# Scores of layers 1 and 2 from separate queries and keys, one head on each half of the array's rows

## Chip, cores and metric

The kernel runs on the 8 cores of one Trainium2 chip, each with its own 64 of the 512 samples and no exchange between them. The metric is the device time of the slowest core, in microseconds, as the median of several executions.

## What is computed

Three layers of multi-head attention over 40 fields, two heads of 64, each with a residual projection, ReLU and layer norm, and a logistic read-out:

```python
q, k, v = (heads(Wq), heads(Wk), heads(Wv))              # 2 heads of 64
att = softmax(einsum('bhfd,bhgd->bhfg', q, k) / sqrt(64))
o = relu(einsum('bhfg,bhgd->bhfd', att, v) + x @ Wr.T)
h = (o - mu) * rsqrt(var + 1e-5) * lnw + lnb             # the next layer's x
y = sigmoid(h.reshape(B, 40 * 128) @ Wf.T + bf)
```

Layer 0 has 64 input features, layers 1 and 2 have 128. Everything is float32 at the interface.

## The kernel before

A core's samples are cut into 22 tiles of three samples (P = 120 tokens), and these into six streams of 3, 4, 4, 4, 4 and 3 tiles. A unit k is one stream in one layer; k runs from 0 to 17, and layer(k) = k // 6. Products are made of float16 parts: each operand is split into a high part, copied by ScalarE, and a low part, the difference, mostly by VectorE; a product is then hi*hi + hi*lo + lo*hi.

The order of work is written out by hand for each engine: begin(), slot(k) for k = 6 to 15, and end(). Units overlap. In slot(k) TensorE does scores(k), project_keys(k+1), attend(k-2), transpose_input(k+2), transpose_probs(k-1) and project_values(k-1); VectorE and ScalarE have lists of their own, and semaphores join the four.

- **Score weights.** For each layer and head the 128 x 128 matrix that joins Wk and Wq is made once (affine_weights, copy_qk on ScalarE, scores_weights on TensorE) and kept as a_hi and a_lo.
- **Keys.** project_keys(k, h) gives y = A_h x for each head in its bank of y_ps; copy_y_hi (L534, ScalarE) and copy_y_lo (L789, VectorE) split it.
- **Queries.** The queries' side of a score is x itself. spread(k) (L510, ScalarE) copies x_hi and x_lo of a unit into q_hi and q_lo, where each sample's 40 columns have 80 zero columns on either side (step P = 120). A window of 128 columns of it, the stationary operand, puts a sample's 40 rows in the right place of the tile and zeros in the others.
- **Scores.** scores(k) (L1198) makes, for each sample, one matmul a part with both heads' 80 columns moving, on all 128 rows: 36 matmuls for four tiles in layers 1 and 2, 27 for three.
- **Softmax.** maxima (L797) and shift (L803) on VectorE, exp on ScalarE, sums and inverses on VectorE, normalise (L384, GpSimd) to the probabilities P, transpose_probs (L1210, TensorE), copy_pt_hi (L565, ScalarE), copy_pt_lo (L832, VectorE), attend (L1229, TensorE).
- **The next layer's input.** apply_norm (GpSimd) gives normed, transpose_input (L1099, TensorE) writes xt_ps, copy_x_hi (L498, ScalarE) and copy_x_lo (L771, VectorE) split it.

PSUM is full: two banks each for y_ps, vr_ps and pt_ps, one for s_ps, and one for xt_ps, in which the layers' weights (w_ps) are made as well.

Of the kernel before, what the change touches and what calls it, by code (L numbers as in the profile page):

```python
# [35 lines left out]

W_SCALE = 64.0
P_SCALE = 64.0
S_SCALE = 1.0 / HD ** 0.5 / W_SCALE


def build(nc, x, w0_qk, w0_vr, w12, ln, read_out, out):
# [7 lines left out]
    with ctx:  # L50
# [22 lines left out]
        affine = sb("affine", [D, LAYERS - 1, D])  # L73
        w_qk = sb("w_qk", [D, 2, D])
        a_hi = sb("a_hi", [D, LAYERS, H, D], f16)
# [50 lines left out]
        pt_ps = pb("pt_ps", 2)  # L126
        s_ps, xt_ps = pb("s_ps"), pb("xt_ps")
        w_ps = xt_ps

# [22 lines left out]
        affine_built = sem("affine_built")  # L152
        qk_copied = sem("qk_copied")
        layer_weights_ready = sem("layer_weights_ready")
# [107 lines left out]

        def q_window(buf, k, n):

            at = PAD + n * P - n % SPT * F
            return buf[:, k % PAD_BUFS, at:at + WIDE]

# [211 lines left out]
        def _(act):  # L479
# [20 lines left out]
            def spread(k):  # L500

                if k == 0:
                    act.wait_ge(q_hi_zeroed, 1)
                if k == STREAMS:
                    act.wait_ge(q_lo_zeroed, PAD_BUFS)
# [3 lines left out]
                for buf, q in ((x0, q_hi),) if layer(k) == 0 else ((x_hi, q_hi), (x_lo, q_lo)):  # L509
                    ins = act.activation(q_columns(q, k), by_sample(x_columns(buf, k), tiles(k) * SPT), ACT.Copy)  # L510
                ins.then_inc(q_done, 1)
# [12 lines left out]

            def copy_qk(l):
                act.wait_ge(layer_weights_ready, l)
                act.activation(w_qk[:].rearrange("p n d -> p (n d)"), w_ps[:, 0:2 * D], ACT.Copy).then_inc(qk_copied, 1)
# [77 lines left out]
            def begin():  # L605
# [12 lines left out]
                copy_x_hi(3)  # L618
                copy_qk(1)
                vr_weights_high(1)  # L620
# [8 lines left out]
                copy_pt_hi(0, 1)  # L629
                a_high(1)  # L630
                spread(3)
# [9 lines left out]
                copy_pt_hi(1, 1)  # L641
                copy_qk(2)
                vr_weights_high(2)
# [13 lines left out]
                copy_y_hi(5, 0)  # L657
                a_high(2)
                add_eps(1)
# [9 lines left out]
                copy_v_hi(3)  # L669
                spread(6)  # L670
                copy_y_hi(6, 0)
# [10 lines left out]
            def slot(k):  # L682
                copy_v_hi(k - 2)
                spread(k + 1)
                copy_y_hi(k + 1, 0)
                copy_y_hi(k + 1, 1)
                add_eps(k - 3)
                if not last_layer(k - 3):
                    negate_means(k - 3)
                exp(k)  # L690
                relu(k - 2, 0)
                relu(k - 2, 1)
                copy_x_hi(k + 2)
                copy_pt_hi(k - 1, 0)
                copy_pt_hi(k - 1, 1)

            def end():
                copy_v_hi(14)
                sum_weighed(12)
                spread(17)  # L700
                copy_y_hi(17, 0)
# [42 lines left out]
        def _(dve):  # L744
# [29 lines left out]
            def a_low(l):  # L774
                dve.wait_ge(a_hi_done, l + 1)
                dve.scalar_tensor_tensor(a_lo[:, l, :, :], a_view(l), W_SCALE, a_hi[:, l, :, :], ALU.mult, ALU.subtract)\
                    .then_inc(a_lo_done, 1)
# [7 lines left out]
            def copy_y_lo(k, first, end):  # L785

                cols = tiles(k) * P
                dve.wait_ge(y_hi_copied, H * k + end)
                dve.tensor_tensor(y_lo[:, first:end, 0:cols],  # L789
                                  y_ps[:].rearrange("p (h c) -> p h c", h=H)[:, first:end, 0:cols],  # L790
                                  y_hi[:, first:end, 0:cols], ALU.subtract).then_inc(y_lo_copied, end - first)

            def maxima(k):
                th = tiles(k) * H
                scores = s_ps[0:P, 0:th * F].rearrange("p (a f) -> p a f", f=F)
                dve.wait_ge(scores_ready, k + 1)
                dve.tensor_reduce(smax[:, 0:th], scores, AX.X, ALU.max).then_inc(max_done, 1)  # L797

            def shift(k):
                th = tiles(k) * H  # L800
                scores = s_ps[0:P, 0:th * F].rearrange("p (a f) -> p a f", f=F)
                dve.wait_ge(max_done, k + 1)
                dve.tensor_tensor(shifted[:, 0:th, :], scores,  # L803
                                  smax[:, 0:th].rearrange("p (a b) -> p a b", b=1).to_broadcast([P, th, F]),
                                  ALU.subtract).then_inc(shift_done, 1)

# [249 lines left out]
        def _(pe):  # L1056
# [14 lines left out]
            def affine_weights(l):  # L1071

                pe.wait_ge(w12_loaded[l - 1], 16)
                pe.wait_ge(affine_built, 2 * l)
                pe.wait_ge(a_lo_done, l)
                w = w12_in[:, l - 1, :, :]
                for n in (Q, K):
                    pe.matmul(w_ps[:, n * D:(n + 1) * D], w[:, n, :], affine[:, l - 1, :], start=True, stop=True)
                pe.matmul(w_ps[:, 2 * D:4 * D], affine[:, l - 1, :], w[:, V:R + 1, :].rearrange("p n d -> p (n d)"),
                          start=True, stop=True).then_inc(layer_weights_ready, 1)  # L1080

            def scores_weights(l):
                pe.wait_ge(qk_copied, l)

                pe.wait_ge(vr_lo_done, l + 1)
                for h in range(H):
                    rows = slice(h * HD, (h + 1) * HD)
                    if h > 0:

                        pe.wait_ge(a_ready, H * l + h)  # L1090
                    pe.matmul(a_view(l)[:, h, :], w_qk[rows, K, :], w_qk[rows, Q, :], start=True, stop=True)\
                        .then_inc(a_ready, 1)

            def transpose_input(k):
                pe.wait_ge(normed_done, k - STREAMS + 1)
                if k == STREAMS:
                    pe.wait_ge(a_lo_done, LAYERS)
                for t in range(tiles(k)):
# [82 lines left out]
            def scores(k):  # L1181
                pe.wait_ge(y_hi_copied, H * (k + 1))
                pe.wait_ge(y_lo_copied, H * (k + 1))
                pe.wait_ge(q_done, k + 1)
                if exists(k - 1):
                    pe.wait_ge(shift_done, k)
                for t in range(tiles(k)):
                    for s in range(SPT):
                        n = t * SPT + s
                        hi, lo = (y[:, :, n * F:(n + 1) * F] for y in (y_hi, y_lo))  # L1190
                        if layer(k) == 0:
                            xs = q_window(q_hi, k, n)
                            parts = ((xs, hi), (xs, lo))
                        else:
                            x_h, x_l = q_window(q_hi, k, n), q_window(q_lo, k, n)
                            parts = ((x_h, hi), (x_h, lo), (x_l, hi))
                        for m, (xs, y) in enumerate(parts):
                            ins = pe.matmul(s_ps[:, t * H * F:(t + 1) * H * F], xs, y,  # L1198
                                            start=(s == 0 and m == 0), stop=(s == SPT - 1 and m == len(parts) - 1))
                ins.then_inc(scores_ready, 1)  # L1200
# [33 lines left out]
            def begin():  # L1234
# [15 lines left out]
                transpose_probs(0, 0)  # L1250
                scores_weights(1)
                transpose_probs(0, 1)
# [22 lines left out]
                project_keys(5, 0)  # L1275
                scores_weights(2)
# [4 lines left out]
                transpose_input(6)  # L1281
                transpose_probs(3, 0)
                transpose_probs(3, 1)
                project_values(3, 0)
                project_values(3, 1)
# [11 lines left out]
            def slot(k):  # L1297
# [95 lines left out]
```

## Time and profile before

| | |
|---|---|
| median of 3 executions | 112.5 us (112.29 to 113.0) |
| the profiled execution | 112.23 us |
| its span, first to last instruction of the slowest core | 110.5 us (all cores 109.6 to 110.5) |
| TensorE, matmuls | 99.9 us (90%), 1416 instructions |
| TensorE, weight loads | 81.2 us (73%) |
| VectorE | 103.8 us (94%), 351 instructions |
| ScalarE | 94.1 us (85%), 257 instructions |
| GpSimd | 86.4 us (78%), 146 instructions |
| granted TensorE clock, mean of a core | 0.982 to 0.990 |

The spans of the cores lie within 1%. A matmul's record runs to a modelled end, well after the next one has started; its rate is read from the distance between starts. In the profile PE is TensorE, PEld its weight loads, DVE is VectorE, ACT is ScalarE, POOL is GpSimd.

### The profile page before, as it was taken

The page shows a single profiled execution, that of the slowest core. Times are in us where ns is not written, and L with a number is a line of the kernel's source. Part 1 is how long each engine was busy: PE and PEld are TensorE (multiplying, and loading weights), DVE is VectorE, ACT ScalarE, POOL GpSimd, SP SyncE. Part 2 cuts the span into 40 slices and gives each one's busy share as a digit, 9 for nine tenths or more (in the row PEclk, how much of TensorE's full clock was granted, in tenths as well). Part 3 has the DMA queues.
Part 4 walks back from the last instruction along what each step waited for, and adds up shares of the span by engine and source line. Part 5 has one row for each costly group of instructions (what it writes and reads, how often), then busy time and mean ns, then how long its engine had stood idle before and what let it go on. Part 6 is the DMA issues. An engine that isn't in the chain of part 4 may idle for free. (4 is left out here: it accounts for less than half of the span.)

```text
span 110.5 us, 4021 instructions; the slowest of 8 cores (109.6 to 110.5 us)
## 1 busy us (share of the span) xinstructions
PE 99.9 (90%) x1416; PEld 81.2 (73%) x1416; DVE 103.8 (94%) x351; ACT 94.1 (85%) x257; POOL 86.4 (78%) x146
## 2 busy tenths in 40 slices
PE   5899799999899999999999999999999999996700
PEld 1337577887778797879798989797888897974600
DVE  5785989999999999999999999999999999999992
ACT  4655999999899899989898898998999887859950
POOL 6950399599999999999687999798999747569770
PEclk9999999999999999999999999999999999999996
DMA  3789100000000000000000000000000000000000
GB/s 84 90 183 328 34 0 6 3 9 0 3 0 6 0 0 6 0 6 0 0 9 3 0 6 0 0 6 0 0 6 0 9 0 3 9 0 0 0 0 0
DMA packets 1408, 2.23 MB, mean 20 GB/s; under 512 B 309, under 2 KB 1005, under 8 KB 1389
## 3 DMA queue, kind: packets, MB, share of 16 engines
q1 hardware_dynamic: 1309, 1.90, 7.2%
q8 instruction: 11, 0.18, 0.7%
q10 hardware_dynamic: 80, 0.09, 0.2%
q14 instruction: 8, 0.07, 0.2%
HBM read 1.99 MB, written 0.00 MB: 18 GB/s over the span
## 5 line engine op out<-in xcount | busy, mean ns | idle before, releaser
L384 POOL TENSOR_TENSOR probs<-expd,rsum_own 120x480 f32<-120x480 f32 (+1 forms) x36 | 32.5, 925 | 1.5 <-POOL rsum_own L372 0.2
L534 ACT ACTIVATE y_hi<-y_ps 128x480 f16<-128x480 f32 (+1 forms) x36 | 18.9, 538 | 4.9 <-PE s_ps L1198 2.3
L395 POOL TENSOR_TENSOR rstd<-var_eps,minus_half 120x4 f32<-120x4 f32 (+1 forms) x18 | 17.2, 958 | 6.4 <-ACT var_eps L594 6.2
L1198 PE MATMUL s_ps<-y_hi,q_hi 128*128 128x80 f16 x198 | 21.4, 205 | 0.8 <-DVE y_lo L789 0.8
L1198 PE MATMUL s_ps<-y_lo,q_hi 128*128 128x80 f16 x198 | 21.4, 205 | 0.0
L401 POOL TENSOR_SCALAR normed<-o_sb,neg_mean,rstd 120x128 f32<-120x128 f32 x44 | 19.3, 453 | 2.1 <-POOL rstd L395 2.1
L832 DVE TENSOR_TENSOR pt_lo<-pt_ps,pt_hi 120x480 f16<-120x480 f32 (+3 forms) x25 | 19.8, 806 | 0.3 <-ACT pt_hi L565 0.2
L1198 PEld LDWEIGHTS s_ps<-y_hi,q_hi 128*128 128x128 f16 x198 | 18.7, 102 | 1.8 <-ACT y_hi L534 1.2
L1198 PEld LDWEIGHTS s_ps<-y_lo,q_hi 128*128 128x128 f16 x198 | 18.6, 102 | 0.4 <-issue 0.2
L789 DVE TENSOR_TENSOR y_lo<-y_ps,y_hi 128x480 f16<-128x480 f32 (+1 forms) x32 | 18.2, 603 | 0.3 <-ACT y_hi L534 0.2
L565 ACT ACTIVATE pt_hi<-pt_ps 120x480 f16<-120x480 f32 (+1 forms) x36 | 17.8, 554 | 0.2 <-PE pt_ps L1210 0.2
L1210 PE MATMUL pt_ps<-ident,probs 120*120 120x120 f32 x132 | 17.4, 268 | 0.5 <-DVE pt_lo L832 0.3
L1210 PEld LDWEIGHTS pt_ps<-ident,probs 120*120 120x120 f32 x132 | 14.1, 137 | 1.6 <-POOL probs L384 1.2
L1198 PE MATMUL s_ps<-y_hi,q_lo 128*128 128x80 f16 x132 | 15.3, 202 | 0.0
L837 DVE BATCH_NORM_STATS2 stats<-o_sb 120x6 f32<-120x128 f32 x66 | 14.6, 275 | 0.0
L1229 PE MATMUL vr_ps<-v_hi,pt_hi 120*128 120x64 f16 x126 | 13.0, 193 | 0.4 <-DVE pt_lo L832 0.4
L1229 PEld LDWEIGHTS vr_ps<-v_hi,pt_hi 120*128 120x128 f16 x126 | 11.3, 98 | 2.6 <-issue 1.2
L1198 PEld LDWEIGHTS s_ps<-y_hi,q_lo 128*128 128x128 f16 x132 | 13.2, 100 | 0.0
L1229 PE MATMUL vr_ps<-v_hi,pt_lo 120*128 120x64 f16 x126 | 13.0, 193 | 0.0
L1229 PE MATMUL vr_ps<-v_lo,pt_hi 120*128 120x64 f16 x126 | 13.0, 193 | 0.0
L1229 PEld LDWEIGHTS vr_ps<-v_lo,pt_hi 120*128 120x128 f16 x126 | 11.2, 98 | 1.2
L1165 PE MATMUL vr_ps<-vr_hi,x_hi 128*128 128x256 f16 x41 | 11.2, 273 | 0.3 <-ACT o_sb L580 0.2
(137 smaller groups left out, 300.5 us busy)
## 6 DMA issues: line engine op xcount, KB each, us to landing
w_in<-in_w SPq DMA_DIRECT2D x2, 256.0 KB, 6.8
x_t<-in_x SPq DMA_DIRECT2D x1, 420.0 KB, 7.4
x_t<-in_x SPq DMA_DIRECT2D x2, 120.0 KB, 4.8
x_t<-in_x SPq DMA_DIRECT2D x1, 240.0 KB, 6.4
read_out_in<-in_read_out SPq DMA_DIRECT2D x1, 180.5 KB, 7.5
w_qk_in<-in_w_qk SPq DMA_DIRECT2D x1, 128.0 KB, 2.5
w_vr_in<-in_w_vr SPq DMA_DIRECT2D x1, 128.0 KB, 5.7
x_t<-in_x ACTq DMA_DIRECT2D x1, 90.0 KB, 2.7
```

The costliest lines, as they stand in the source:

```text
L384: pool.tensor_tensor(probs[:, half * TILES:half * TILES + nt, :, :], expd[:, k % 2, own, :].rearrange("p a (s f) -> p a s f", s=1).to_broa ...
L395: pool.tensor_tensor(rstd[:, k % NORM_BUFS, 0:nt], var_eps[:, k % 2, 0:nt], minus_half[:, 0:nt], ALU.pow).then_inc(rstd_done, 1)
L401: ins = pool.tensor_scalar(normed[:, stream(k), t, :], o_sb[:, k % 2, t, :], neg_mean[:, k % 2, t:t + 1], rstd[:, k % NORM_BUFS, t:t + 1], ...
L534: act.activation(y_hi[:, h, 0:cols], y_ps[:, h * 512:h * 512 + cols], ACT.Copy).then_inc(y_hi_copied, 1)
L565: act.activation(pt_hi[:, k % 2, half * nt:(half + 1) * nt, 0:P], pt_view(k)[:, half, :, :], ACT.Copy)\
L789: dve.tensor_tensor(y_lo[:, first:end, 0:cols], y_ps[:].rearrange("p (h c) -> p h c", h=H)[:, first:end, 0:cols], y_hi[:, first:end, 0:col ...
L832: dve.tensor_tensor(lo, pt_view(k)[:, first:end, :, :], hi, ALU.subtract).then_inc(pt_lo_copied, end - first)
L837: ins = dve.bn_stats(stats[:, k % 2, t, :], o_sb[:, k % 2, t, :])
L1165: ins = pe.matmul(vr_banks(k)[:, t * 2 * D:(t + 1) * 2 * D], xs, w, start=(t % 2 == 0 and m == 0), stop=(m == len(parts) - 1), skip_group_ ...
L1198: ins = pe.matmul(s_ps[:, t * H * F:(t + 1) * H * F], xs, y, start=(s == 0 and m == 0), stop=(s == SPT - 1 and m == len(parts) - 1))
L1210: ins = pe.transpose(pt_view(k)[:, half, a, :], probs[:, half * TILES + a, :, :].rearrange("p s f -> p (s f)"), ident[0:P, 0:P])
L1229: ins = pe.matmul(vr_banks(k)[:, at:at + HD], p[:, k % 2, a, :], v[:, k % V_BUFS, t, d], start=False, stop=True, skip_group_check=True)
```

## The change

In layers 1 and 2 the score matrix is no longer made. a_hi and a_lo now hold Wq and Wk with the layer norm's affine part folded in (scaled by QK_SCALE = 8 each), so project_keys(k, 0) gives the queries of both heads on 128 rows and project_keys(k, 1) the keys. The scores of head h use rows 64h to 64h + 63 alone: for each sample and part there are two matmuls of 40 columns in place of one of 80, one for each head, into two different banks of s_ps. The queries are copied from y_ps straight into the padded q_hi by ScalarE and q_lo by VectorE; spread is gone for these layers. copy_qk and scores_weights are gone, and affine_weights makes Wq and Wk in one product. s_ps takes two banks, so xt_ps has none of its own and uses y_ps; for that, the input transposes of unit k+2 wait for y_lo of the queries of unit k+1 and stand behind transpose_probs(k-1) on TensorE, and ScalarE copies x_hi(k+2) between the two halves of pt_hi(k-1). Layer 0 keeps its matrices and its 128-row scores.

```diff
+QK_SCALE = W_SCALE ** 0.5
...
-        s_ps, xt_ps = pb("s_ps"), pb("xt_ps")
-        w_ps = xt_ps
+        s_ps = pb("s_ps", H)
+        xt_ps = y_ps
+        w_ps = s_ps[:, 512:1024]
...
+        def scores_view(k):
+            nt = tiles(k)
+            if layer(k) == 0:
+                return s_ps[0:P, 0:nt * H * F].rearrange("p (a f) -> p a f", f=F)
+            return s_ps[0:P, :].rearrange("p (h c) -> p h c", h=H)[:, :, 0:nt * F].rearrange("p h (t f) -> p h t f", f=F)
...
             def a_high(l):
-                act.wait_ge(a_ready, H * (l + 1))
-                act.activation(a_hi[:, l, :, :], a_view(l), ACT.Copy, scale=W_SCALE).then_inc(a_hi_done, 1)
+                if l == 0:
+                    act.wait_ge(a_ready, H)
+                else:
+                    act.wait_ge(layer_weights_ready, l)
+                act.activation(a_hi[:, l, :, :], a_view(l), ACT.Copy, scale=W_SCALE if l == 0 else QK_SCALE).then_inc(a_hi_done, 1)
...
             def copy_y_hi(k, h):
                 cols = tiles(k) * P
                 act.wait_ge(y_ready, H * k + h + 1)
+                if layer(k) > 0 and h == 0:
+                    act.wait_ge(scores_ready, k - PAD_BUFS + 1)
+                    act.activation(q_columns(q_hi, k), by_sample(y_ps[:, 0:cols], tiles(k) * SPT), ACT.Copy).then_inc(y_hi_copied, 1)
+                    return
...
             def slot(k):                       # ScalarE
                 copy_v_hi(k - 2)
-                spread(k + 1)
                 copy_y_hi(k + 1, 0)
...
+                copy_pt_hi(k - 1, 0)
                 copy_x_hi(k + 2)
-                copy_pt_hi(k - 1, 0)
                 copy_pt_hi(k - 1, 1)
...
                 dve.wait_ge(y_hi_copied, H * k + end)
+                if layer(k) > 0 and first == 0:
+                    dve.tensor_tensor(q_columns(q_lo, k), by_sample(y_ps[:, 0:cols], tiles(k) * SPT), q_columns(q_hi, k),
+                                      ALU.subtract).then_inc(y_lo_copied, 1)
+                    return
...
             def transpose_input(k):
                 pe.wait_ge(normed_done, k - STREAMS + 1)
-                if k == STREAMS:
-                    pe.wait_ge(a_lo_done, LAYERS)
+                pe.wait_ge(y_lo_copied, H * k if k == STREAMS else H * (k - 1) + 1)
...
-                            x_h, x_l = q_window(q_hi, k, n), q_window(q_lo, k, n)
-                            parts = ((x_h, hi), (x_h, lo), (x_l, hi))
...
+                        for m, (q, y) in enumerate(((q_hi, y_hi), (q_hi, y_lo), (q_lo, y_hi))):
+                            for h in range(H):
+                                rows = slice(h * HD, (h + 1) * HD)
+                                at = h * 512 + t * F
+                                ins = pe.matmul(s_ps[:, at:at + F], q_window(q, k, n, rows), y[rows, 1, keys],
+                                                start=(s == 0 and m == 0), stop=(s == SPT - 1 and m == 2))
...
             def slot(k):                       # TensorE
...
-                transpose_input(k + 2)
                 transpose_probs(k - 1, 0)
                 transpose_probs(k - 1, 1)
+                transpose_input(k + 2)
```

In begin() the same moves are made for unit 6 alone; transpose_input(7) stays ahead of transpose_probs(4).

## Rows read from the trace of the kernel before

**Rows 1.** Busy us and (instructions) of PE, PEld, DVE, ACT, POOL by stretch

```profile
16.00:36.00 20.00, 19.35 (x282) 16.11 (x281) 19.95 (x67) 19.38 (x55) 17.95 (x28) 1.00 0.02 4
36.00:92.00 56.00, 55.94 (x873) 48.22 (x872) 55.94 (x176) 51.50 (x137) 47.90 (x82) 1.00 0.01 2
...
98.00:110.00 12.00, 5.58 (x76) 4.18 (x74) 9.92 (x58) 7.75 (x31) 7.36 (x10) 0.93 0.00 0
```

**Rows 2.** TensorE in order of time, one slot: start us, us recorded

```profile
51.85 0.20 PE L1198 MATMUL s_ps<-y_hi,q_hi 128*128 128x80 f16 x1
...
53.10 0.20 PE L1198 MATMUL s_ps<-y_hi,q_lo 128*128 128x80 f16 x1
...
55.06 0.51 PE L1099 MATMUL xt_ps<-ident,normed 120*128 120x120 f32 x3
55.40 0.98 PE L1210 MATMUL pt_ps<-ident,probs 120*120 120x120 f32 x8
...
57.53 0.20 PE L1198 MATMUL s_ps<-y_hi,q_hi 128*128 128x80 f16 x1
```

**Rows 3.** VectorE in order of time, the same slot

```profile
53.09 0.68 DVE L822 SCALAR_TENSOR_TENSOR v_lo<-vr_ps,v_hi 120x512 f16<-120x512 f32 x1
...
54.68 1.21 DVE L789 TENSOR_TENSOR y_lo<-y_ps,y_hi 128x480 f16<-128x480 f32 x2
...
57.09 0.48 DVE L771 TENSOR_TENSOR x_lo<-xt_ps,x_hi 127x360 f16<-127x360 f32 x1
...
58.70 0.68 DVE L822 SCALAR_TENSOR_TENSOR v_lo<-vr_ps,v_hi 120x512 f16<-120x512 f32 x1
```

**Rows 4.** Groups of instructions, shapes apart: xcount, busy us, mean ns, idle before

```profile
L510 ACT ACTIVATE q_hi<-x_hi 128x480 f16<-128x480 f16 x8 | 4.8, 599 | 0.4 <-DVE x_lo L771 0.2
L510 ACT ACTIVATE q_lo<-x_lo 128x480 f16<-128x480 f16 x8 | 4.7, 591 | 0.0
L498 ACT ACTIVATE x_hi<-xt_ps 127x480 f16<-127x480 f32 x8 | 4.6, 578 | 0.0
```

**Rows 5.** Two halves of the rows, and 22 columns: order of time, min/median/max ns, group

```profile
3.31 0.58 PE L1068 MATMUL vr_ps<-w_qk_in 64*128 64x128 f32 x2 [0.57 <-DMA w_qk_in<-in_w_qk]
...
3.31 0.29 PEld L1068 LDWEIGHTS vr_ps<-w_qk_in 64*128 64x128 f32 x2 [1.47 <-DMA w_qk_in<-in_w_qk]
...
L1068 PE MATMUL vr_ps<-w_qk_in x4: 417/497/577, 3.3 to 3.7; 64*128 64x128 f32 x4
...
104.56 0.21 PE L1346 MATMUL s_ps<-neg_wfb_sum,in_sample 120*3 120x22 f32 x2
...
L1346 PE MATMUL s_ps<-neg_wfb_sum,in_sample 120*3 120x22 f32 x2 | 0.2, 182 | 0.0
```

**Rows 6.** TensorE around the score weights of layer 2, in order of time

```profile
26.55 0.32 PE L1133 MATMUL y_ps<-x,a_lo 128*128 128x360 f16 x1
26.79 1.03 PE L1091 MATMUL xt_ps<-w_qk 64*128 64x128 f32 x4
27.75 0.33 PE L1133 MATMUL y_ps<-x,a_hi 128*128 128x360 f16 x1
27.91 0.32 PE L1133 MATMUL y_ps<-x,a_lo 128*128 128x360 f16 x1
...
28.97 0.19 PE L1229 MATMUL vr_ps<-v_hi,pt_hi 120*128 120x64 f16 x1 [0.39 <-DVE pt_lo L832]
...
29.29 0.19 PE L1229 MATMUL vr_ps<-v_hi,pt_lo 120*128 120x64 f16 x1
...
28.94 0.10 PEld L1229 LDWEIGHTS vr_ps<-v_hi,pt_hi 120*128 120x128 f16 x1 [0.48 <-issue]
```

**Rows 7.** ScalarE and VectorE around unit 6's input, in order of time

```profile
29.80 0.47 ACT L539 ACTIVATE y_lo<-y_ps 128x360 f16<-128x360 f32 x1
30.14 0.48 ACT L498 ACTIVATE x_hi<-xt_ps 127x360 f16<-127x360 f32 x1
...
30.79 0.48 DVE L771 TENSOR_TENSOR x_lo<-xt_ps,x_hi 127x360 f16<-127x360 f32 x1
```

More of the change, by code:

```diff
@@ L508, in spread @@
                 x_lo_wait(act, k)
-                for buf, q in ((x0, q_hi),) if layer(k) == 0 else ((x_hi, q_hi), (x_lo, q_lo)):
-                    ins = act.activation(q_columns(q, k), by_sample(x_columns(buf, k), tiles(k) * SPT), ACT.Copy)
-                ins.then_inc(q_done, 1)
+                act.activation(q_columns(q_hi, k), by_sample(x_columns(x0, k), tiles(k) * SPT), ACT.Copy).then_inc(q_done, 1)
             def a_high(l):
-                act.wait_ge(a_ready, H * (l + 1))
-                act.activation(a_hi[:, l, :, :], a_view(l), ACT.Copy, scale=W_SCALE).then_inc(a_hi_done, 1)
+                if l == 0:
[3 more added lines that the diff above has]
+                act.activation(a_hi[:, l, :, :], a_view(l), ACT.Copy, scale=W_SCALE if l == 0 else QK_SCALE).then_inc(a_hi_done, 1)
             def vr_weights_high(l):
@@ L669, in begin @@
                 copy_v_hi(3)
-                spread(6)
                 copy_y_hi(6, 0)
@@ L699, in end @@
                 sum_weighed(12)
-                spread(17)
                 copy_y_hi(17, 0)
@@ L1074, in affine_weights @@
                 pe.wait_ge(affine_built, 2 * l)
[L1075 to L1079, printed above, removed]
-                          start=True, stop=True).then_inc(layer_weights_ready, 1)
[L1082 to L1092, printed above, removed]
+                if l > 1:
+                    pe.wait_ge(a_lo_done, l)
+                    pe.wait_ge(vr_lo_done, l)
+                pe.matmul(w_ps[:, 0:2 * D], affine[:, l - 1, :], w12_in[:, l - 1, Q:K + 1, :].rearrange("p n d -> p (n d)"),
+                          start=True, stop=True)
+                pe.matmul(w_ps[:, 2 * D:4 * D], affine[:, l - 1, :], w12_in[:, l - 1, V:R + 1, :].rearrange("p n d -> p (n d)"),
+                          start=True, stop=True).then_inc(layer_weights_ready, 1)
             def transpose_input(k):
                 pe.wait_ge(normed_done, k - STREAMS + 1)
-                if k == STREAMS:
-                    pe.wait_ge(a_lo_done, LAYERS)
+                pe.wait_ge(y_lo_copied, H * k if k == STREAMS else H * (k - 1) + 1)
                 for t in range(tiles(k)):
@@ L1183, in scores @@
                 pe.wait_ge(y_lo_copied, H * (k + 1))
-                pe.wait_ge(q_done, k + 1)
+                if layer(k) == 0:
+                    pe.wait_ge(q_done, k + 1)
+                if k == STREAMS:
+                    pe.wait_ge(q_lo_zeroed, PAD_BUFS)
+                    pe.wait_ge(a_lo_done, LAYERS)
+                    pe.wait_ge(vr_lo_done, LAYERS)
                 if exists(k - 1):
@@ L1189, in scores @@
                         n = t * SPT + s
-                        hi, lo = (y[:, :, n * F:(n + 1) * F] for y in (y_hi, y_lo))
+                        keys = slice(n * F, (n + 1) * F)
                         if layer(k) == 0:
-                            xs = q_window(q_hi, k, n)
-                            parts = ((xs, hi), (xs, lo))
-                        else:
-                            x_h, x_l = q_window(q_hi, k, n), q_window(q_lo, k, n)
-                            parts = ((x_h, hi), (x_h, lo), (x_l, hi))
-                        for m, (xs, y) in enumerate(parts):
-                            ins = pe.matmul(s_ps[:, t * H * F:(t + 1) * H * F], xs, y,
-                                            start=(s == 0 and m == 0), stop=(s == SPT - 1 and m == len(parts) - 1))
+                            for y in (y_hi, y_lo):
+                                ins = pe.matmul(s_ps[:, t * H * F:(t + 1) * H * F], q_window(q_hi, k, n), y[:, :, keys],
+                                                start=(s == 0 and y is y_hi), stop=(s == SPT - 1 and y is y_lo))
+                            continue
+                        for m, (q, y) in enumerate(((q_hi, y_hi), (q_hi, y_lo), (q_lo, y_hi))):
[4 more added lines that the diff above has]
+                                                start=(s == 0 and m == 0), stop=(s == SPT - 1 and m == 2))
                 ins.then_inc(scores_ready, 1)
```

43 lines of the change are left out of this document (19 added, 24 removed).

## The prediction, made before the result was known

> **What bounds the kernel now.** I read the page first (TensorE, VectorE, ScalarE and GpSimd all busy for most of the span), then each engine's busy time by stretch, which says which of the four matter [rows 1]. From 36 to 92 us TensorE and VectorE are both busy for 55.94 of 56.00 us, ScalarE for 51.50, GpSimd for 47.90. That proves little for TensorE, since a matmul's recorded 0.20 us overlaps the next five, so I took one slot of each engine in order of time and counted starts. The slot of TensorE that begins at 51.85 holds 36 scores matmuls, the last from 53.10 (35 steps of 36 ns), then keys, attention, from 55.06 the input transposes, from 55.40 those of the probabilities, the values, and the next slot begins at 57.53: 5.68 us, and the starts leave no hole [rows 2]. VectorE's cycle, from one v_lo to the next, is 53.09 to 58.70 = 5.61 us [rows 3]. So two engines are full side by side. A relief of ScalarE buys nothing by itself, one of TensorE nothing that VectorE doesn't allow, and an addition to either is paid in full.
>
> The profiled execution took 112.23 us, a span of 110.5 and 1.7 around it, 0.27 under the median of 112.5. I sum against 112.23 and carry the difference over. A change under 1% (1.1 us) can't be told from none here.
>
> **ScalarE.** In layers 1 and 2 both spreads go: 8 x 599 and 8 x 591 ns in units of four tiles, the four short units in proportion (three quarters of the columns), some 13 us in all [rows 4]; the copy of the queries lands in q_hi directly. Two copies of w_qk go, too. All of it lies beside the two full engines: worth 0, and at most the few tenths that VectorE may wait on ScalarE outside the full stretches.
>
> **VectorE.** No instruction is added or dropped, and each keeps its element count. New are shapes: q_lo is written, and q_hi read, in runs of 40 with a step of 120, and the scores lie in two banks. No VectorE row shows that. The nearest is ScalarE, whose spread into such runs takes 599 ns against 578 for the plain copy of 480 columns into x_hi [rows 4]: +0.02 us, times 12 units = 0.25. The lower end is 0, since that difference may be ScalarE's source and not the runs; nothing in it is a gain. I take 0.1.
>
> **TensorE, the scores.** Before: 36 matmuls of 80 columns in a four-tile unit, 1.29 us; 27 in a short one, 27 x 36 ns = 0.97. After: 72 and 54 of 40 columns, 396 more over 8 long and 4 short units, each with a weight load of its own. The question is whether the two heads run at once.
> - They use rows 0 to 63 and 64 to 127 and write different banks. The trace has one such pair: the score weights of layer 0. Two matmuls of up to 577 ns lie together within 0.58 us, and their two weight loads within 0.29 [rows 5]. So loads and products of the two halves overlap.
> - What does a pair cost in a stream of pairs? 80 columns cost 36 ns a matmul [rows 2], 64 columns of attention 29 ns (12 from 28.97 to 29.29) [rows 6]. That slope would give 19 ns at 40 columns. But the two products of 22 columns, 182 ns each and 0.21 together, start 28 ns apart [rows 5]: a floor. The ends for a pair are 19 (overlapped, no floor) and 57 (not overlapped, twice the floor). I take 28, the nearest two rows being 28 and 29.
> - 36 x 28 ns = 1.01 us and 27 x 28 ns = 0.76.
>
> Then the array goes from 128 rows to 64 and back once a unit. The score weights of layer 2 show it warm. The keys matmul at 26.55 streams 360 columns, as the one at 27.75 does until 27.91, so it is through at 26.71; the 64-row product is recorded from 26.79, 0.08 us later, and its weight load isn't hidden (an f16 load leads its product by 0.03, 28.94 to 28.97). Back: the group ends at 26.79 + 1.03 = 27.82, its last product (272 ns, of which some 0.11 is streaming) began at 27.55, and the keys follow at 27.75, 0.09 after it has streamed [rows 6]. In and out are 0.2 us a unit; I take 0.22, 2.6 us over twelve, with 0.08 and 0.4 (the load as slow as in f32, twice) as ends. The Trainium skill's page "TensorEngine Tiling (Array Packing)", section "Key Properties", says that a change of tiling mode drains the engine, which speaks against this change; by that rule, the trace agrees, with the two gaps above. Without such drains TensorE would be 0.28 us a long unit cheaper, and VectorE would swallow it.
>
> Together 1.01 + 0.22 = 1.23 against 1.29, and 0.76 + 0.22 = 0.98 against 0.97: TensorE stays where it was, within 0.1 us a slot. It breaks even at (1.29 - 0.22) / 36 = 29.7 ns a pair in a long unit and 27.8 in a short one; each ns above costs (8 x 36 + 4 x 27) = 396 ns, 0.4 us.
>
> **TensorE, the rest.** The two score-weight products go, 26.79 to 27.75 = 0.96 us for layer 2 and as much for layer 1. The layer weights keep their columns (two products of 128 become one of 256). The 1.9 us lie in or just ahead of the stretch in which VectorE is busy for 19.95 of 20.00 us [rows 1], so I count 0; if VectorE didn't hold that stretch it would be a gain of up to 1.9.
>
> **The order of the transposes.** xt now shares a bank with the queries' y_ps. In a regular slot the transposes wait for y_lo(k+1, 0), the first of the two from 54.68, through at 55.3. With P ahead of them (0.98 us as recorded, the next work starting before its end) they start near 55.9: 0.6 us of cover. x_hi then ends near 57.0, on a ScalarE with a microsecond less to do, and x_lo is due on VectorE at 57.09 [rows 2, 3]: just covered. Queued behind a late transpose would be the values and the next scores; behind a late x_lo pt_lo, v_lo and the maxima, on which exp and P depend. The first time, unit 6, isn't covered. ScalarE ran x_hi(6) at 30.14 and VectorE x_lo(6) at 30.79 [rows 7]. The transposes now wait for all of y_lo(5), whose first half ScalarE writes from 29.80 to 30.27. Three of them, 0.51 us as recorded [rows 2], make 30.8; x_hi 0.48 more and 0.05 to pass on, so x_lo starts at 31.35: 0.56 us lost on a full VectorE (ends 0, if ScalarE comes to y_lo(5) earlier, and 0.9). In unit 7 the wait is one for y_lo(6, 0), and its x_lo is itself due 0.56 later: met. No DMA is touched, no queue of SP or GpSimd passed.
>
> **Sum.** 112.23 + 0.56 (unit 6) + 0.1 (shapes) + 0 (TensorE) - 0.2 (the holes that an emptier ScalarE and a shorter start may give back; VectorE has 2 us of them in 98 to 110 alone, rows 1, mostly behind its own results) = 112.7, on the median's scale 112.8 to 113.0. I say 112.8.
>
> **Rivals.**
> 1. The heads don't overlap in a stream, and each matmul pays the 28 ns. For: the pair of [rows 5] is two deep, in the first 4 us; 72 loads and 72 products are another thing. Against: both its loads and its products overlap. A long unit then costs 72 x 28 = 2.02, + 0.22 - 1.29 = +0.95; a short one 1.51 + 0.22 - 0.97 = +0.76; 8 x 0.95 + 4 x 0.76 = 10.6 us on a TensorE that is the only bound: 123. It decides from a pair above 50 ns. 12%. The Trainium skill's page "TensorE: Matmul & The Clock Gate", Part 1, has starts never under about 25 ns apart; by its figure taken over both halves, an estimate, 120. The same page's Part 3 has starts on different rows 4 ns apart, and there the trace's pair is on its side.
> 2. They overlap in part, 31 to 45 ns a pair, or the switches cost 0.4 us. At 36 ns: 396 x 7 = 2.8 us, against which VectorE's own 0.4 falls away: 115. For: a pair is four instructions where two were. 20%.
> 3. A pair costs 19 to 24 ns, unit 6 loses nothing, and VectorE's holes at the start and in the tail close by 1.3 us: 111.0. Against: 36 to 92 us holds 0.06 us to win. 11%.
> 4. The forecast, with VectorE the bound: 111.4 to 113.6. 57%.
>
> That the change doesn't do what it says (two heads at a time) is rival 1.
>
> **How the numbers follow.** Faster by over 1% is rival 3, 0.11; slower by over 1% rivals 1 and 2, 0.32; the rest 0.57. The range runs from 111.2 over most of rival 2 to 117 (41 ns a pair) and leaves out rival 1 and parts of the other two. The likeliest case's own range is 111.4 to 113.6.
>
> **What would show it.** VectorE's cycle 5.6 us as before; the scores of a long unit within 1.0 to 1.1 us, in pairs some 28 ns apart, with 0.1 us lost on either side; one hole of some 0.5 us ahead of x_lo near 31 us; ScalarE busy 13 us less. It would be wrong with single starts 25 ns or more apart, with y_lo or the maxima longer by over 0.05 us, or with TensorE waiting for y_lo ahead of every transpose.

## The result and the profile after

The changed kernel takes 113.58 us (113.48 to 113.67), against 112.5 before: 1.0087 times as long, interval 1.006 to 1.0113. The forecast was 112.8, and this is 0.8 above it: within 1%, the case given the highest chance, but on its slower side. The profiled execution has a span of 111.8 us (all cores 110.2 to 111.8).

The busy times of the whole execution, from the page:

```profile
PE 97.7 (87%) x1800; PEld 74.7 (67%) x1800; DVE 104.0 (93%) x351; ACT 83.6 (75%) x231; POOL 86.3 (77%) x146
```

The same stretches as [rows 1], after; the columns are the same:

```profile
16.00:36.00 20.00, 17.32 (x259) 14.13 (x260) 19.12 (x62) 17.77 (x49) 18.04 (x29) 1.00 0.01 3
36.00:92.00 56.00, 55.55 (x1250) 44.61 (x1249) 56.00 (x180) 42.64 (x116) 46.91 (x81) 1.00 0.01 4
98.00:112.00 14.00, 6.73 (x102) 5.12 (x100) 11.17 (x62) 8.59 (x32) 8.61 (x11) 0.87 0.00 1
```

From 36 to 92 us VectorE is as full as before (56.00 of 56.00) and ScalarE has fallen from 51.50 to 42.64: relief that bought nothing in the sum. VectorE's cycle, from one v_lo to the next, averages 5.30 us over the ten regular slots in the middle and over all cores, against 5.29 before (the 5.61 of [rows 3] was one of the longer ones). The stretch that lost is the one ahead of it, where VectorE is busy for 19.12 us and no longer for 19.95. The place is unit 6. The fence shows TensorE, ScalarE and VectorE there, in order of time (start us, us recorded, what it waited for in brackets), where [rows 7] had it before. The last fence adds two lines of the kernel before:

```profile
29.86 1.01 PE L1222 MATMUL pt_ps<-ident,probs 120*120 120x120 f32 x8
30.79 0.50 PE L1103 MATMUL y_ps<-ident,normed 120*128 120x120 f32 x3
```
```profile
30.18 0.47 ACT L553 ACTIVATE y_lo<-y_ps 128x360 f16<-128x360 f32 x1
31.41 0.47 ACT L512 ACTIVATE x_hi<-y_ps 127x360 f16<-127x360 f32 x1 [0.76 <-PE y_ps L1103]
```
```profile
31.07 0.18 DVE L832 RECIPROCAL rsum<-ssum 120x8 f32<-120x8 f32 x1
31.91 0.53 DVE L780 TENSOR_TENSOR x_lo<-y_ps,x_hi 127x360 f16<-127x360 f32 x1 [0.66 <-ACT x_hi L512]
```
```profile
29.47 0.47 PE L1099 MATMUL xt_ps<-ident,normed 120*128 120x120 f32 x3
30.68 0.18 DVE L817 RECIPROCAL rsum<-ssum 120x8 f32<-120x8 f32 x1
```

Read it upwards: VectorE stands idle for x_hi(6), ScalarE for the transposes, and these start at 30.79 and no longer at 29.47, behind P(3) in TensorE's list and behind y_lo(5), which ends 0.14 us ahead of them (30.18 + 0.47 = 30.65). Of these 1.32 us 0.39 are the later start of this whole core (its reciprocal is at 31.07 and was at 30.68), so 0.93 is the kernel's. I call "the hole" what x_lo(6) loses: it starts 0.84 us after the reciprocal does, and 0.10 before, so 0.74, of which the view shows 0.66 as idle time. To compare executions without the arrival of the input, which differs from core to core and run to run by up to 2 us, I measured VectorE from the start of its first maxima on, as the mean of the eight cores. From there to x_lo(6): 21.23 us before, 21.95 after. From x_lo(6) to x_lo(12): 31.74 and 31.77. From there to the last instruction, y_out: 46.19 and 46.28. So of the kernel's own 0.84 us the hole has 0.72 and the other 78 us together 0.12. From VectorE's first instruction to its first maxima lie 8.14 us before and 8.30 after in these two executions, a distance that runs from 7.5 to 9.6 us over cores and kernels in which nothing before it was changed. It is no effect that can be told from chance.

### The profile page after: what moved, and what is told of

The parts are those of the page before. It is cut to its first block and busy times, and to the rows that moved or that the text cites. A ratio compares the mean times of both kernels' runs of the same rounds, so it can differ in the third digit from the quotient of the medians.

```text
span 111.8 us, 4751 instructions; the slowest of 8 cores (110.2 to 111.8 us)
## 1 busy us (share of the span) xinstructions
PE 97.7 (87%) x1800; PEld 74.7 (67%) x1800; DVE 104.0 (93%) x351; ACT 83.6 (75%) x231; POOL 86.3 (77%) x146
## 5 line engine op out<-in xcount | busy, mean ns | idle before, releaser
L579 ACT ACTIVATE pt_hi<-pt_ps 120x480 f16<-120x480 f32 (+1 forms) x36 | 18.8, 541 | 0.3 <-PE pt_ps L1222 0.2
L544 ACT ACTIVATE q_hi<-y_ps 128x480 f16<-128x480 f32 (+1 forms) x12 | 6.4, 537 | 11.1 <-PE y_ps L1137 11.1
L548 ACT ACTIVATE y_hi<-y_ps 128x480 f16<-128x480 f32 (+1 forms) x24 | 12.6, 537 | 2.5 <-PE s_ps L1202 2.0
L803 DVE TENSOR_TENSOR y_lo<-y_ps,y_hi 128x480 f16<-128x480 f32 (+1 forms) x20 | 11.9, 602 | 0.2 <-ACT y_hi L548 0.2
L1210 PEld LDWEIGHTS s_ps<-y_hi,q_hi 64*128 64x128 f16 x264 | 10.1, 92 | 2.5 <-issue 2.5
L386 POOL TENSOR_TENSOR rsum_own<-rsum,in_sample 120x24 f32<-120x24 f32 (+1 forms) x18 | 4.1, 227 | 10.0 <-DVE rsum L832 9.9
L1210 PE MATMUL s_ps<-y_hi,q_hi 64*128 64x40 f16 x264 | 11.4, 177 | 0.0
L1210 PE MATMUL s_ps<-y_hi,q_lo 64*128 64x40 f16 x264 | 11.2, 176 | 0.0
L1210 PE MATMUL s_ps<-y_lo,q_hi 64*128 64x40 f16 x264 | 11.2, 176 | 0.0
```

Source lines behind the costliest of these rows:

```text
L579: act.activation(pt_hi[:, k % 2, half * nt:(half + 1) * nt, 0:P], pt_view(k)[:, half, :, :], ACT.Copy)\
L803: dve.tensor_tensor(y_lo[:, first:end, 0:cols], y_ps[:].rearrange("p (h c) -> p h c", h=H)[:, first:end, 0:cols], y_hi[:, first:end, 0:col ...
L1210: ins = pe.matmul(s_ps[:, at:at + F], q_window(q, k, n, rows), y[rows, 1, keys], start=(s == 0 and m == 0), stop=(s == SPT - 1 and m == 2))
```

## The experiments

Times are medians; each ratio is to the kernel before, run on the same chip beside it, with medians from 112.6 to 113.0. That chip was another one for experiments 5 and 6, so compare ratios and distances between experiments and not times. "Distance" is VectorE's, from the first maxima, as above.

**1. Unit 6's transposes put back.** Changed kernel, in which the transposes of unit 6 alone go to the bank in which the layers' weights are made, so that they need no y_lo and stand ahead of P(3) again. The regular slots stay as changed.

```diff
+        def xt_of(k):
+            return w_ps if k == STREAMS else xt_ps
...
-                pe.wait_ge(y_lo_copied, H * k if k == STREAMS else H * (k - 1) + 1)
+                if k == STREAMS:
+                    pe.wait_ge(a_lo_done, LAYERS)
+                    pe.wait_ge(vr_lo_done, LAYERS)
+                else:
+                    pe.wait_ge(y_lo_copied, H * (k - 1) + 1)
...
+                transpose_input(6)
                 transpose_probs(3, 0)
                 transpose_probs(3, 1)
-                transpose_input(6)
```

> The changed kernel, but the input transposes of unit 6 go into the second bank of s_ps (free until the scores of unit 6) and stand ahead of the transposes of P(3), as in the kernel before. Theory A (the change costs what VectorE loses at unit 6, 0.74 us of the 1.0, and TensorE's scores cost nothing): the hole ahead of x_lo near 31.9 us is gone, VectorE's distance from the first smax to that x_lo is 21.2 us again as before, and the time is about 112.8 us, 0.7 under the changed kernel and 0.2 to 0.3 over the one before. Theory B (the loss is spread over the regular slots, by array switches or the shared bank): VectorE only waits elsewhere and the time stays at 113.3 or more.

112.85 us, ratio 1.0019 (0.9996 to 1.0042). The distance to x_lo(6) is 21.21 us and the hole is gone. ScalarE and VectorE around unit 6, and then the first stretch:

```profile
30.43 0.48 ACT L515 ACTIVATE x_hi<-s_ps 127x360 f16<-127x360 f32 x1
30.78 1.05 ACT L582 ACTIVATE pt_hi<-pt_ps 120x480 f16<-120x480 f32 x2
```
```profile
30.96 0.19 DVE L835 RECIPROCAL rsum<-ssum 120x8 f32<-120x8 f32 x1
31.06 0.49 DVE L783 TENSOR_TENSOR x_lo<-s_ps,x_hi 127x360 f16<-127x360 f32 x1
```
```profile
16.00:36.00 20.00, 18.00 (x268) 15.06 (x269) 19.86 (x65) 18.18 (x50) 18.03 (x29) 1.00 0.01 4
```

x_lo follows the reciprocal with no idle time. One edit at one unit takes back what the change lost, up to 0.05 us of distance at the end (99.21 against 99.16; the changed kernel has 100.00).

**2. The regular slots' transposes ahead of P, with their new wait.** This asks whether the other half of the reordering was worth anything.

```diff
             def slot(k):                       # TensorE
+                transpose_input(k + 2)
                 transpose_probs(k - 1, 0)
                 transpose_probs(k - 1, 1)
-                transpose_input(k + 2)
...
             def slot(k):                       # ScalarE
+                copy_x_hi(k + 2)
                 copy_pt_hi(k - 1, 0)
-                copy_x_hi(k + 2)
                 copy_pt_hi(k - 1, 1)
```

> The changed kernel with the regular slots' input transposes back ahead of P on TensorE, and x_hi(k+2) back ahead of both halves of pt_hi(k-1) on ScalarE. They still wait for y_lo(k+1, 0). Theory A (TensorE has only 0.1 to 0.2 us to spare a slot, and y_lo ends some 0.3 us after TensorE would reach the transposes): TensorE sits idle 0.2 to 0.4 us ahead of each, about what it has gained, and the time is 0 to 2 us longer than the changed kernel's, 113.5 to 115.5. Theory B (the place of the transposes doesn't matter, as VectorE alone sets the pace): no wait longer than 0.1 us and 113.5.

115.47 us, ratio 1.0271 (1.0242 to 1.0301). The waits of TensorE (engine, line, released by: total us, times, longest), here and then in the changed kernel; the last fence is the middle stretch of this one:

```profile
PE y_ps L1103 <- DVE q_lo L800: 3.0, 9, 0.5
```
```profile
PE y_ps L1103 <- DVE q_lo L800: 0.7, 2, 0.5
```
```profile
36.00:92.00 56.00, 53.22 (x1162) 43.14 (x1161) 54.75 (x172) 40.81 (x111) 45.83 (x79) 1.00 0.01 3
```

TensorE now stands ahead of nine of the eleven transposes that follow unit 6, P behind it, and VectorE loses 1.25 us in that stretch, 0.8 of it idle ahead of pt_lo. With P ahead the wait shows in two units, 7 and 9 (0.51 and 0.18 us). So, once the wait is there, the place behind P is worth 2.1 us in the regular slots (1.0271 less 1.0087; 2.16 in distance), and costs 0.7 in unit 6. It is no gain over the kernel before, which has no such wait.

**3. The kernel before, with unit 6 as in the changed one.** The order and the wait, nothing else: spreads, 128-row scores and banks stay.

```diff
             def transpose_input(k):
...
                 if k == STREAMS:
                     pe.wait_ge(a_lo_done, LAYERS)
+                    pe.wait_ge(y_lo_copied, H * k)
...
-                transpose_input(6)
                 transpose_probs(3, 0)
                 transpose_probs(3, 1)
+                transpose_input(6)
```

> The kernel before, but the input transposes of unit 6 stand behind the transposes of P(3) and wait for all of y_lo(5), as they do in the changed kernel; nothing else is changed. Theory A: a hole of 0.6 to 0.75 us ahead of x_lo(6) appears here as well, and the kernel before gets slower by 0.6 to 0.8 us, to 113.2: this order alone makes three quarters of the change's loss. Theory B (the loss needs the new scores or banks): the time stays within 0.2 us of 112.5.

113.39 us, ratio 1.0086 (1.0053 to 1.0119), with a distance of 21.95 us and this on VectorE:

```profile
31.55 0.19 DVE L817 RECIPROCAL rsum<-ssum 120x8 f32<-120x8 f32 x1
32.40 0.53 DVE L771 TENSOR_TENSOR x_lo<-xt_ps,x_hi 127x360 f16<-127x360 f32 x1 [0.66 <-ACT x_hi L498]
```

Both directions agree: this edit alone makes the loss (99.92 in distance to the end, against 100.00 in the changed kernel and 99.16 before), and undoing it alone takes it back.

**4. The heads one after the other.** In a unit all products of head 0 come first, then all of head 1, so that neighbours always use the same 64 rows. As many instructions as in the changed kernel.

```diff
-                        for m, (q, y) in enumerate(((q_hi, y_hi), (q_hi, y_lo), (q_lo, y_hi))):
-                            for h in range(H):
+                    for h in range(H):
+                        for n in range(tiles(k) * SPT):
+                            for m, (q, y) in enumerate(((q_hi, y_hi), (q_hi, y_lo), (q_lo, y_hi))):
```

> The changed kernel, but in layers 1 and 2 all products of head 0 of a unit are issued first and then all of head 1, so that neighbours use the same rows. Theory A (the two heads overlap because neighbours use different rows, and starts on the same rows are 25 ns apart): the scores of a long unit take 72 x 25 = 1.8 us in place of 0.92, TensorE becomes the bound, with 0.88 us more a long unit and 0.66 a short one less the 0.1 to 0.2 it has to spare: 7 to 9 us slower, 121 to 123. Theory B (the engine's queue finds the overlap by itself): no change, 113.5.

119.67 us, ratio 1.0631 (1.0596 to 1.0666). One unit of four tiles on TensorE, here and in the changed kernel, where "x2" is a pair of heads; to be read are the distances between starts:

```profile
55.50 0.19 PE L1203 MATMUL s_ps<-y_hi,q_hi 64*128 64x40 f16 x1
55.53 0.18 PE L1203 MATMUL s_ps<-y_lo,q_hi 64*128 64x40 f16 x1
...
57.22 0.18 PE L1203 MATMUL s_ps<-y_hi,q_lo 64*128 64x40 f16 x1
57.33 0.38 PE L1137 MATMUL y_ps<-x_hi,a_hi 128*128 128x480 f16 x1
```
```profile
52.95 0.27 PE L1169 MATMUL vr_ps<-vr_lo,x_hi 128*128 128x256 f16 x1
53.06 0.27 PE L1169 MATMUL vr_ps<-vr_hi,x_lo 128*128 128x256 f16 x1
53.27 0.19 PE L1210 MATMUL s_ps<-y_hi,q_hi 64*128 64x40 f16 x2
53.30 0.18 PE L1210 MATMUL s_ps<-y_lo,q_hi 64*128 64x40 f16 x2
...
54.16 0.18 PE L1210 MATMUL s_ps<-y_hi,q_lo 64*128 64x40 f16 x2
54.27 0.38 PE L1137 MATMUL y_ps<-x_hi,a_hi 128*128 128x480 f16 x1
```

In turn, 72 products take 55.50 to 57.22 = 1.72 us, 71 steps of 24.2 ns. In pairs, 53.27 to 54.16 = 0.89 us, 35 steps of 25.5 ns on average (from the starts in nanoseconds: the first is 38 to 40, all others 25 or 26), and within a pair the second head starts 3 to 4 ns after the first. The pair costs 1.3 ns more than one product does. Neighbours in a pair use other rows and also write another bank than each other; this experiment takes both away at once, so which of the two lets them overlap isn't separated. In the middle stretch the engines have changed places:

```profile
36.00:92.00 56.00, 55.96 (x1092) 47.15 (x1093) 53.00 (x161) 37.89 (x105) 43.58 (x76) 1.00 0.01 3
```

VectorE has fallen from 56.00 to 53.00 us busy: TensorE alone is the bound. It also gives TensorE's slack. The scores cost 0.82 us more in each of 8 long units and 0.60 in each of 4 short ones, 9.0 in all, and the kernel is 6.1 longer than the changed one. So TensorE had, by this estimate, some 2.9 us to spare over twelve units, 0.24 each, that VectorE didn't let it use. I had expected 121 to 123, with 0.1 to 0.2 to spare.

**5 and 6. Less on VectorE.** If VectorE is the bound, work taken from it should pay in both kernels. Of each tile of a unit's read-out dot products VectorE sums two and GpSimd with ScalarE the others; here VectorE sums one. It was tried on the kernel of experiment 1 and on the one before.

```diff
-            return tiles(k) if k == UNITS - 1 else 2
+            return tiles(k) if k == UNITS - 1 else 1
```

> The changed kernel with unit 6's transposes in the spare bank and ahead of P(3), as in the first experiment, and dve_dots 1 in place of 2 for units 12 to 16: in the last layer VectorE sums one tile's read-out product instead of two, GpSimd weighs one tile more and ScalarE sums it. Theory A (VectorE is the bound, ScalarE and TensorE have room): VectorE loses five pieces of 0.21 us; the two in full slots come back in full, of the three in the tail at least one, so 0.4 to 1.0 us less than the first experiment: 111.9 to 112.4. Theory B (TensorE is as full as VectorE): no change, 112.8.

> The kernel before with dve_dots 1 in place of 2 for units 12 to 16 and nothing else. Theory A (TensorE and VectorE are both full there, and in its last-layer slots VectorE is the longer one by some tenths): 0 to 0.6 us less than before, 111.9 to 112.5, and less gained than by the same edit on the changed kernel, where TensorE has some 0.2 us a slot to spare. Theory B (ScalarE or GpSimd can't take the work): up to 0.5 us slower.

113.55 us, ratio 1.0046 (1.0017 to 1.0074), and 113.32, ratio 1.0038 (1.0012 to 1.0063): slower than the kernel before, where a gain was expected. Against experiment 1 the intervals overlap and don't decide, but the distance to y_out does: 99.61 against 99.21, and 99.66 against 99.16 in experiment 6. Up to the maxima of unit 16 it does gain, 0.50 us in experiment 5 (81.68 against 82.18). Behind them 0.9 is lost. Part of it are waits for ScalarE, which got more sums; the first isn't there in experiment 1, and the second is 0.2. Two of VectorE's waits in experiment 5:

```profile
DVE centred_dots L916 <- ACT weighed L618: 0.5, 1, 0.5
DVE pt_lo L850 <- ACT pt_hi L582: 0.5, 1, 0.5
```

**7 and 8. The same for units 12 and 13 alone,** which are far from the tail.

```diff
-            return tiles(k) if k == UNITS - 1 else 2
+            return tiles(k) if k == UNITS - 1 else 1 if k < 14 else 2
```

> As the fifth experiment, but dve_dots is 1 for units 12 and 13 alone, whose sums fall in full slots, and 2 again for 14 to 16, whose sums fall in the tail. Theory A (the slots gave back 0.4 to 0.5 us by the maxima of unit 16, and the tail lost it to the longer work of ScalarE and GpSimd for units 14 to 16): the 0.4 us stay to the end, ratio to the kernel before 0.996 to 0.999, about 112.4. Theory B (the tail starts from something else than VectorE, so that what the slots give is lost in any case): 1.001 to 1.003 as in the first experiment.

> The kernel before with dve_dots 1 for units 12 and 13 alone. Theory A (the same slots give back some 0.35 us there too): ratio 0.996 to 0.998, so that the old and the repaired new scores end within 0.3% of each other again. Theory B (only a relieved TensorE lets VectorE keep it): 1.000.

112.59 us, ratio 0.9999 (0.9972 to 1.0025), and 112.37, ratio 0.9991 (0.9965 to 1.0017). The distances to y_out are 99.03 against 99.21 in experiment 1, and 99.05 against 99.16 before: a gain of 0.1 to 0.2 us that the times can't resolve, and less than the 0.35 to 0.4 expected. At the maxima of unit 16 it was still 0.51 (81.67 against 82.18). Of this 0.28 goes at the next instruction, which the view doesn't show as a wait. GpSimd and VectorE there, in experiment 1 and then in experiment 7:

```profile
92.35 0.73 POOL L428 TENSOR_TENSOR weighed<-o_sb,wf_scaled 120x256 f32<-120x256 f32 x1
92.45 0.66 DVE L894 SCALAR_TENSOR_TENSOR centred_dots<-mean_var,wf_sum,dots 120x3 f32<-120x3 f32 x1
```
```profile
91.45 1.03 POOL L428 TENSOR_TENSOR weighed<-o_sb,wf_scaled 120x384 f32<-120x384 f32 x1
91.56 0.94 DVE L894 SCALAR_TENSOR_TENSOR centred_dots<-mean_var,wf_sum,dots 120x3 f32<-120x3 f32 x1
```

centred_dots on VectorE has three columns and is recorded for 0.66 us; with eight columns and no weighed beside it it takes 0.23 in the tail. In both places, as on every core of every run, it ends 0.02 us after GpSimd's weighed, and when weighed gets a third tile and is 0.30 us longer, it is 0.28 longer. It needs nothing from this weighed, which ScalarE sums only later. Experiment 5 has it twice, 0.94 and 1.02 for 0.66 and 0.76 us. No run moves one away from the other, so that GpSimd holds it up is the likely reading and not shown.

No version here beats the kernel before by more than its measurement tells, and none with the change is clearly faster than the same one without it.

**9 and 10. The order alone, and the wait alone,** each in the kernel before, one execution each. Experiment 9 moves transpose_input(6) behind transpose_probs(3) and adds no wait. Experiment 10 adds the wait for y_lo(5) and leaves the order.

```diff
-                transpose_input(6)
                 transpose_probs(3, 0)
                 transpose_probs(3, 1)
+                transpose_input(6)
```

> The kernel before with the transposes of unit 6 behind those of P(3), without the wait for y_lo(5). Read by the distance from VectorE's first smax to x_lo(6), 21.23 us before and 21.95 in the third experiment. Theory A (P(3) holds them: its second half waits for GpSimd, and the transposes begin when it is through): 21.9 to 22.0. Theory B, as predicted (the wait for y_lo(5) holds them): 21.2 to 21.5.

```diff
                 if k == STREAMS:
                     pe.wait_ge(a_lo_done, LAYERS)
+                    pe.wait_ge(y_lo_copied, H * k)
```

> The kernel before with the wait for all of y_lo(5) ahead of unit 6's transposes, which keep their place ahead of P(3). Theory A (either of the two alone costs nearly all): ScalarE's y_lo(5) ends at 30.3, the transposes follow and x_lo(6) is 0.5 to 0.7 us late, a distance of 21.8 to 21.9; P(3) and values(3) move behind and may cost a few tenths further on. Theory B (the wait is free by itself): 21.2 to 21.4.

Single executions of 113.94 and 113.69 us. The distance to x_lo(6) is 21.91 and 21.95 us, the hole 0.69 and 0.74. Each by itself makes the loss of both, up to 0.05. The wait alone loses another 0.2 us between x_lo(6) and x_lo(12) (31.95 against 31.74), with P(3) and the values behind it. The order alone, TensorE, GpSimd and ScalarE:

```profile
30.39 1.07 PE L1210 MATMUL pt_ps<-ident,probs 120*120 120x120 f32 x8
31.30 0.47 PE L1099 MATMUL xt_ps<-ident,normed 120*128 120x120 f32 x3
```
```profile
28.84 1.94 POOL L384 TENSOR_TENSOR probs<-expd,rsum_own 120x480 f32<-120x480 f32 x2
```
```profile
31.89 0.47 ACT L498 ACTIVATE x_hi<-xt_ps 127x360 f16<-127x360 f32 x1 [0.71 <-PE xt_ps L1099]
```

P's second half can't start before GpSimd is through with it, 28.84 + 1.94 = 30.78, and the input transposes start 0.52 after that. The wait alone, TensorE, ScalarE and VectorE:

```profile
30.89 0.50 PE L1100 MATMUL xt_ps<-ident,normed 120*128 120x120 f32 x3 [0.77 <-ACT y_lo L539]
31.23 0.98 PE L1211 MATMUL pt_ps<-ident,probs 120*120 120x120 f32 x8
```
```profile
30.28 0.47 ACT L539 ACTIVATE y_lo<-y_ps 128x360 f16<-128x360 f32 x1
31.51 0.47 ACT L498 ACTIVATE x_hi<-xt_ps 127x360 f16<-127x360 f32 x1 [0.76 <-PE xt_ps L1100]
```
```profile
32.01 0.53 DVE L771 TENSOR_TENSOR x_lo<-xt_ps,x_hi 127x360 f16<-127x360 f32 x1 [0.66 <-ACT x_hi L498]
```

y_lo(5) is through at 30.75, the transposes start 0.14 later, they are through at 31.39 and x_hi starts 0.12 later, that is through at 31.98 and x_lo starts 0.03 later.

## Why the prediction held, and where it missed

**VectorE as the bound: right.** Its middle stretch shows no idle time in the changed kernel and 0.06 us before, and giving ScalarE 10.5 us back (94.1 to 83.6) bought nothing in the sum. My 13 us were the sum of the spreads' own durations, without the two copies of w_qk (399 ns each), 13.9 with them. Records of ScalarE that follow each other overlap (29.80 + 0.47 against the next start at 30.14, 0.13 us, in [rows 7]), and 26 fewer instructions (257 to 231) with 0.13 each are 3.4 less, which makes the 10.5: a busy time falls by an instruction's step, not by its duration.

**The scores: the mechanism right, the pair too dear.** The heads do run at once. The pair takes 25.5 ns, and I had taken 28 between ends of 19 and 57; the scores of a long unit take 0.90 us from first to last start and not 1.0 to 1.1. My floor came from two lone products; the one in a stream is 24.2 ns (experiment 4). Rival 1, which took it over both halves, is experiment 4 and not the change. The Trainium skill's page "TensorE: Matmul & The Clock Gate" has in Part 1 a start-to-start floor of about 25 ns and in Part 3 some 4 ns between products on different rows: the rows here agree within 1 ns, with 24.2 and 3 to 4, and the two heads share one such floor.

**The switches: right.** In, the first pair starts 0.21 us after the last product of 256 columns, where such products follow each other in 0.11 (and the first product of 80 columns did before the change). Out, the keys start 0.11 after the last pair, where pairs follow in 0.025. That is 0.10 and 0.09, against my 0.22 for both. The Trainium skill's page "TensorEngine Tiling (Array Packing)", "Key Properties", says that a change of mode drains the engine; these two gaps agree with it.

**TensorE neutral: right in its worth, off in its size.** From the start of the last product ahead of the scores to the start of the keys, a long unit takes 1.21 us against 1.40 before, a short one 0.98 against 1.07. Over twelve that is 8 x 0.19 + 4 x 0.09 = 1.9 us given back, and experiment 4 finds 2.9 us of slack, what there was before included. None of it shows in the time, since VectorE doesn't come sooner.

**VectorE's shapes: I took 0.1, it is 0.** The maxima and the shift, whose scores now lie in two banks, take 478 and 461 ns in a long unit and took 479 and 462. The new copy beside the plain one, in the changed kernel (count | busy us, mean ns | idle before):

```profile
L803 DVE TENSOR_TENSOR y_lo<-y_ps,y_hi 128x480 f16<-128x480 f32 x13 | 8.3, 645 | 0.2 <-ACT y_hi L548 0.2
L800 DVE TENSOR_TENSOR q_lo<-y_ps,q_hi 128x480 f16<-128x480 f32 x8 | 5.1, 643 | 0.0
```

**Unit 6: place and kind right, the term too small, and one of two causes.** I had 0.56 us and it is 0.74 (0.72 in distance). The missing 0.2 are the handovers: I allowed 0.05 us for the whole chain from y_lo to x_lo, and it has 0.14 + 0.12 + 0.03 = 0.29 (experiment 10). With them my own sum reads 30.27 + 0.14 + 0.50 + 0.12 + 0.47 + 0.03 = 31.53, and 31.53 - 30.79 = 0.74. And I named only the wait. The order has nearly the same price by itself, 0.69, through P(3), which GpSimd delivers late (experiment 9). Either was enough, so taking only one away would have left 0.69 or 0.74. Experiment 1 removes both.

**Unit 7, which I called met: missed, without a price.** TensorE stands 0.51 us for y_lo(6, 0), the longest of these waits:

```profile
35.67 0.50 PE L1103 MATMUL y_ps<-ident,normed 120*128 120x120 f32 x3 [0.51 <-DVE q_lo L800]
```

VectorE loses nothing by it: x_hi(7) is through 0.10 us ahead of x_lo(7), which is as long as before (0.614 and 0.618 us).

**"Just covered" for x_lo in the regular slots: not quite.** In three units, 8, 10 and 13, x_hi comes at the last moment: it ends 32 ns ahead of x_lo's start, as in unit 6, and 100 ns or more ahead in the others. From the records of all cores, x_lo takes 0.658 us there, against 0.600 to 0.615 in the other long ones and 0.607 to 0.620 before; with the transposes ahead of P (experiment 2) all are at 0.605 to 0.617 again.

```profile
L783 DVE TENSOR_TENSOR x_lo<-y_ps,x_hi x11: 474/611/658, 36.1 to 90.0; 127x480 f16<-127x480 f32 x8, 127x360 f16<-127x360 f32 x3
```

(That is min/median/max in ns of experiment 1.) It also starts later: VectorE's records overlap the one ahead by some 0.08 us elsewhere, and there by 0.05, 0.05 and 0.01. So VectorE waits without an idle time that a view shows. Its list in experiment 1, set side by side with the one before, falls back by 0.08, 0.05 and 0.12 us at these three places.

**"-0.2 given back": it came, at another place, and was used up.** In experiment 1, 0.15 us came back ahead of a pt_lo, 48 us after the first maxima, and 0.11 at two copies of y, at 71 us. Both lie in the middle stretch, and not at the start or in the tail, where I had counted it. The first place, in the kernel before ([rows 3] have the x_lo ahead of it) and in experiment 1:

```profile
57.63 1.16 DVE L832 TENSOR_TENSOR pt_lo<-pt_ps,pt_hi 120x960 f16<-120x960 f32 x1
```
```profile
57.51 0.48 DVE L783 TENSOR_TENSOR x_lo<-y_ps,x_hi 127x360 f16<-127x360 f32 x1
57.90 1.15 DVE L850 TENSOR_TENSOR pt_lo<-pt_ps,pt_hi 120x960 f16<-120x960 f32 x1
```

From x_lo to pt_lo that is 0.54 us and then 0.39, though before the record of x_lo ended only 0.06 ahead of pt_lo. Those 0.06 us were all the idle time that I saw in [rows 1], and "0.06 us to win" was too little for this reason. The three late x_lo (0.25), another pt_lo (0.07) and a dot product (0.09) took more than came back; with steps too small to place, the end is 0.05 later than before, and 0.12 later in the changed kernel behind its x_lo(6). So the terms 0.56 + 0.1 + 0 - 0.2 = 0.46 read 0.72 + 0 + 0 + 0.12 = 0.84 measured.

**The rivals.** Rival 1 is ruled out by the 25.5 ns, rival 2 by these and by switches of 0.19 us and not 0.4. Rival 3 had the pair nearly right (19 to 24 ns) and missed in that a cheaper pair doesn't close VectorE's holes. What stays open is the rest of the measured 1.1 us: 0.84 is located; the medians add some 0.2, which the start (8.14 and 8.30) may be. The ratio's interval, 0.7 to 1.3 us, holds 0.84 as well as 1.1.

## What to carry to other kernels

When a step moves behind a wait, work out its first time by itself: the steady slots had nearly enough cover for it (0.05 us lost to the end in experiment 1, and 2.1 more without the new order), the first unit had none (0.7 lost), and a buffer that was free at that moment removed the loss. Sum such a chain with its handovers, 0.1 us and more each, and look for a second cause of the same length beside the one found, since removing either alone would then show next to nothing. A relief of two engines that aren't the last to arrive (10 us of ScalarE, 2 of TensorE) is worth 0 until the third is relieved, and what is taken off that one must not come back to it through the engines that got it. A busy share of 100% doesn't mean that an engine never waits: compare the starts of its instructions, one list beside the other.

## What the runs showed of the hardware

- Products of 40 columns on the same 64 rows, each with its own weights, start 24.2 ns apart. Alternated between the two halves of the rows, and between two banks, they start 3 to 4 ns apart within a pair and 25.5 ns from pair to pair: nearly twice the rate (0.90 us for 72 products against 1.72).
- From 128 rows to 64 and back costs TensorE 0.10 and 0.09 us, here for float16 products at a granted clock of 1.00, 2.4 GHz.
- VectorE writes and reads runs of 40 float16 elements with a step of 120 as fast as a plain row of 480 (643 and 645 ns).
- An instruction whose input arrives at the last moment can show no idle time ahead of it: x_lo in three units is recorded for 0.658 us for some 0.61 and overlaps the one ahead by 0.01 to 0.05 us for some 0.08, and not with an earlier input.
- A small instruction of VectorE (centred_dots, three columns) was recorded for 0.66 and 0.94 us, ending 0.02 us after a GpSimd instruction of 0.73 and 1.03 that it doesn't depend on. The cause isn't shown.
